# A graph-attention layer with its edge mask ANDed in 32-bit words instead of 16-bit words

## The chip, the cores and the metric

The kernel runs on one core of a Trainium2 chip. The metric is the device time of one execution in microseconds (us); the time given for a kernel is the median of its runs. The kernel before took 1771.53 us (three runs, 1768.88 to 1774.29).

## The reference

x has 8192 rows of 128 numbers, adj is an 8192 x 8192 matrix of zeros and ones. With n = 8192, 4 heads and 32 numbers a head:

```python
h = jnp.maximum(_layernorm(x), 0.0)
h = (h @ W).reshape(n, heads, head_dim)
src = jnp.einsum('nhd,d->nh', h, a[:head_dim, 0])
dst = jnp.einsum('nhd,d->nh', h, a[head_dim:, 0])
e = src[:, :, None] + dst.T[None, :, :]
e = jnp.where(e > 0, e, ALPHA * e)            # ALPHA = 0.2
e = jnp.where(adj[:, None, :] > 0, e, NEG_INF)
attn = jax.nn.softmax(e, axis=-1)
out = jnp.einsum('nhm,mhd->nhd', attn, h).reshape(n, 128)
out = (out - mu) / jnp.sqrt(var + 1e-05) * gamma + beta   # mu, var over a row
return x + out
```

## The kernel before, in words

The exponential of a leaky ReLU of a sum splits into products of row factors and column factors, of which there are two kinds, one for src + dst > 0 and one for the rest. So the attention sum over the neighbours m of a row n becomes two masked sums: one over all neighbours, and one over the neighbours with src + dst below zero. Both masks hold only zero and one value each, and TensorE multiplies them as 8-bit floats with prepared weights (an fp16 pair, high and low part, of the factor times h, and of the factor alone, for each head). The row factors (`coefs`) are applied to the sums at the end.

A start-up of some 140 us normalises x, makes h, src, dst and the weights. Then the main loop runs 512 steps t, 8 blocks of 1024 rows (`BI`) by 64 tiles of 128 columns (`NT`). The 128 partitions are the columns m of a tile, the free dimension holds the rows n of the block. In each step:

- VectorE (`signs`, L718) and ScalarE (L879) compare src with -dst for the 4 heads and write the comparison bytes of the step to `below`, 4 heads x 1024 bytes a partition. VectorE takes one head in even steps and two in odd ones, ScalarE the others. `below` has 4 slots (`DEEP`).
- every second step VectorE converts one unit of the adjacency matrix, 8 KB a partition that was loaded by DMA, to bytes (`edges`, L709). The SP queue transposes them by DMA, two rows packed into one 16-bit number, into `edge_cols` (L386, through the view `cols16`).
- VectorE ANDs the edge bytes of the step, repeated for the 4 heads, with the comparison bytes (`masks`, L732) and writes `maskB`, which has 3 slots (`NMASK`). This is one instruction for the 4 heads. It waits for the comparison bytes of both engines, for TensorE to have used the slot, and every eighth step for four transposes.
- TensorE goes through the 8 row tiles of the block (`products`): one matmul with the edge bytes as the stationary matrix (L979) and five with the masks of the 4 heads (L984 four times, L985). Each row tile has its own PSUM bank, in which it sums over the 64 steps.

At the end of a block VectorE multiplies the 8 banks by `coefs` (L754) and adds up their parts (L740), adds beta to the residual rows (`add_beta`, L762), and normalises the rows in two halves of eight stages (`finish_rows`, L774 to L790), one stage after each AND of the next block's first steps. The order of the work on each engine is the order of the code; semaphores join the engines. The views of the three operands of the AND are made in L225 to L228. The next line after the wait for the slots is the AND:

Of the kernel before, what the change touches and what calls it, by code (L numbers as in the profile page):

```python
# [9 lines left out]
def bass_gat_preln_kernel(nc, x, adj, W, a, gamma, beta, out):  # L10
# [20 lines left out]
    fp8 = mybir.dt.float8e4  # L31
    u16 = mybir.dt.uint16
    u8 = mybir.dt.uint8
    ALU = mybir.AluOpType
    ACT = mybir.ActivationFunctionType
    AX = mybir.AxisListType

    P = 128
    N, F = x.shape
    HD = a.shape[0] // 2  # L40
    H = W.shape[1] // HD
# [18 lines left out]
    BI = IB * P  # L60
# [10 lines left out]
    DEEP = 4  # L71
    NMASK = 3
# [11 lines left out]
    with ctx:  # L84
        def sb(name, shape, dt):
            return ctx.enter_context(nc.sbuf_tensor(name, shape, dt))
# [14 lines left out]
        edge_cols = sb("edge_cols", [P, 2, GJ, BI], fp8)  # L101
        below = sb("below", [P, DEEP, H, BI], fp8)
        maskB = sb("maskB", [P, NMASK, H, BI], fp8)
# [119 lines left out]
        FULL = H * 4 - 1  # L223
        acc = [bank[i][:, 0:FULL * HA].rearrange("p (m c) -> p m c", c=HA) for i in range(IB)]
        cols16 = edge_cols[:, :, :, :].bitcast(u16)  # L225
        below8 = below[:, :, :, :].bitcast(u8)
        below16 = below[:, :, :, :].bitcast(u16)
        maskB16 = maskB[:, :, :, :].bitcast(u16)  # L228

        sd_dram = nc.dram_tensor("sd_scratch", [2 * H, N], fp32, kind="Internal").ap()  # L230

# [101 lines left out]
        def over(ap, n):  # L333
            return ap.unsqueeze(len(ap.shape)).broadcast_to(list(ap.shape) + [n])

        def rstd_rows(step, buf):

            mv, lnst = buf["mv"], buf["lnst"]
            step(nc.gpsimd.tensor_tensor(lnst[:, 0], mv[:, :, 1], epsc[:, 0:GIB], ALU.add))
            return lambda: nc.gpsimd.tensor_tensor(lnst[:, 1], lnst[:, 0], mhalf[:, 0:GIB], ALU.pow)  # L340

        def layernorm_rows(v, step, buf, half, rstd_ready):

            feat, mv, lnst = (buf[k] for k in ("feat", "mv", "lnst"))
            step(v.tensor_tensor(feat, feat, over(mv[:, :, 0], F), ALU.subtract))
            rstd_ready()
            step(v.tensor_tensor(feat, feat, over(lnst[:, 1], F), ALU.mult))
            step(v.tensor_tensor(feat, feat, gam[:, :].unsqueeze(1).broadcast_to([P, GIB, F]), ALU.mult))
            step(v.tensor_tensor(feat, feat, bet[:, :].unsqueeze(1).broadcast_to([P, GIB, F]), ALU.add))
            return lambda: v.tensor_tensor(buf["yout"], feat, buf["x_res"][:, half], ALU.add)  # L350
# [170 lines left out]
        def _(dve):  # L521
# [137 lines left out]
            with dve.If(takes > 0):  # L659
# [62 lines left out]
                def masks(t):  # L722

                    group, j = divmod(t, GJ)
                    if j == 0:
                        for g in range(GR):
                            dve.wait_ge(edges_turned[g], 16 * (group + 1))
                    if t >= NMASK:
                        dve.wait_ge(masks_used, t - NMASK + 1)
                    dve.wait_ge(signs_made, t + 1)  # L730
                    dve.wait_ge(below_made, t + 1)
                    nc.vector.tensor_tensor(maskB16[:, t % NMASK], below16[:, t % DEEP],  # L732
                                            cols16[:, group % 2, j].unsqueeze(1).broadcast_to([P, H, BI // 2]),
                                            ALU.bitwise_and).then_inc(masks_made, 1)

                def add_parts(b, it):
# [62 lines left out]
                for t in range(STEPS):  # L799
                    b, k = divmod(t, NT)  # L800
                    if t + 1 < STEPS:
                        signs(t + 1)
                    if t % 2 == 0 and t // 2 + AHEAD_U < UNITS:
                        edges(t // 2 + AHEAD_U)
                    masks(t)
                    if b > 0:
                        if k == 0:
                            copy_sums(b - 1)
                        if k == 1:
                            add_beta(b - 1)  # L810
                        if 2 <= k < 10:
                            finish_rows(b - 1, 0, k - 2)
                        if 11 <= k < 19:
                            finish_rows(b - 1, 1, k - 11)
# [200 lines left out]
```

## Time and profile before

| | |
|---|---|
| median of three runs | 1771.53 us |
| profiled execution | 1768.23 us, span 1766.6 us |
| TensorE matmuls busy | 1601.0 us, 91% |
| TensorE weight loads busy | 1493.0 us, 85% |
| VectorE busy | 1620.9 us, 92% |
| ScalarE busy | 1419.9 us, 80% |
| the ANDs of L732 | 623.1 us in 512 instructions |
| granted TensorE clock, mean | 0.968 of full speed |

The profiled execution is a single one, with its own time; the span is its part from the first to the last instruction. Busy times of one engine can overlap slightly, since the next instruction of VectorE may be listed as started before the one ahead of it is listed as ended. A wait is put down to what came last.

### The profile page before, as it was taken

The page shows a single profiled execution, that of the slowest core. Times are in us where ns is not written, and L with a number is a line of the kernel's source. Part 1 is how long each engine was busy: PE and PEld are TensorE (multiplying, and loading weights), DVE is VectorE, ACT ScalarE, POOL GpSimd, SP SyncE. Part 2 cuts the span into 40 slices and gives each one's busy share as a digit, 9 for nine tenths or more (in the row PEclk, how much of TensorE's full clock was granted, in tenths as well). Part 3 has the DMA queues.
Part 4 walks back from the last instruction along what each step waited for, and adds up shares of the span by engine and source line. Part 5 has one row for each costly group of instructions (what it writes and reads, how often), then busy time and mean ns, then how long its engine had stood idle before and what let it go on. Part 6 is the DMA issues. An engine that isn't in the chain of part 4 may idle for free. (4 is left out here: it accounts for less than half of the span.)

```text
span 1766.6 us, 55928 instructions
## 1 busy us (share of the span) xinstructions
PE 1601.0 (91%) x25159; PEld 1493.0 (85%) x25159; DVE 1620.9 (92%) x2228; ACT 1419.9 (80%) x1414; POOL 76.9 (4%) x82
## 2 busy tenths in 40 slices
PE   5708999999998999999998999999998999989994
PEld 5707899889997899889997899888997899979994
DVE  6578799999999999999999999999999999999896
ACT  6457789689896898789996799778996899879890
POOL 4000000010000000010000000000000100000000
PEclk9758999999999999999999999999999999999997
DMA  3328999799997999899996989879987989878940
GB/s 100 117 74 245 240 225 244 183 248 240 235 215 181 268 234 233 204 233 242 240 216 183 265 222 232 224 202 242 239 221 197 255 216 236 225 191 210 238 125 14
DMA packets 370864, 369.00 MB, mean 209 GB/s; under 512 B 275520, under 2 KB 300992, under 8 KB 370624
## 3 DMA queue, kind: packets, MB, share of 16 engines
q1 hardware_dynamic: 369584, 364.89, 81.4%
q8 instruction: 198, 3.24, 0.8%
q10 hardware_dynamic: 1040, 0.52, 0.1%
q14 instruction: 42, 0.34, 0.1%
HBM read 293.80 MB, written 4.46 MB: 169 GB/s over the span
## 5 line engine op out<-in xcount | busy, mean ns | idle before, releaser
L984 PE MATMUL psum<-weights,maskB 128*128 128x132 f16 (+1 forms) x16384 | 1513.8, 217 | 0.0
L984 PEld LDWEIGHTS psum<-weights,maskB 128*128 128x128 fp8e4 x16384 | 1265.6, 96 | 93.0
L979 PE MATMUL psum<-weights,edge_cols 128*128 128x264 f16 x4096 | 1145.5, 280 | 51.4 <-DVE maskB L732 50.5
L879 ACT ACTIVATE below<-s_first,steep 128x1024 fp8e4<-128x1024 f32 x640 | 679.6, 1137 | 127.2 <-DVE maskB L732 122.8
L879 ACT ACTIVATE below<-hbig,steep 128x1024 fp8e4<-128x1024 f32 x640 | 679.8, 1137 | 121.6 <-DVE maskB L732 117.0
L985 PE MATMUL psum<-weights,maskB 128*128 128x33 f16 x4096 | 743.7, 182 | 0.0
L732 DVE TENSOR_TENSOR maskB<-below,edge_cols 128x2048 uint16<-128x2048 uint16 x512 | 623.1, 1217 | 78.2 <-PE psum L985 31.7
L979 PEld LDWEIGHTS psum<-weights,edge_cols 128*128 128x128 fp8e4 x4096 | 403.6, 99 | 60.1 <-DVE maskB L732 59.3
L985 PEld LDWEIGHTS psum<-weights,maskB 128*128 128x128 fp8e4 x4096 | 402.6, 98 | 0.0
L709 DVE TENSOR_SCALAR region<-region 128x2048 uint8<-128x2048 f32 x256 | 312.9, 1223 | 10.8 <-DMA region<-in_adj_dram 10.7
L718 DVE TENSOR_SCALAR below<-s_first,negd 128x1024 uint8<-128x1024 f32 x384 | 274.8, 743 | 0.0
L718 DVE TENSOR_SCALAR below<-hbig,negd 128x1024 uint8<-128x1024 f32 x384 | 274.4, 742 | 0.0
L511 POOL TENSOR_TENSOR hbig<-hbig,epsc 128x4 f32<-128x4 f32 x16 | 17.0, 1060 | 1635.9 <-DVE hbig L784 1635.9
L977 PE MATMUL psum<-mean_rows,tiny 128*128 128x132 bf16 x128 | 19.1, 233 | 63.0 <-DVE maskB L732 51.4
L977 PEld LDWEIGHTS psum<-mean_rows,tiny 128*128 128x128 bf16 x128 | 7.9, 99 | 66.7 <-issue 51.6
L754 DVE TENSOR_TENSOR scaled_sums<-psum,coefs 128x495 f32<-128x495 f32 x64 | 42.4, 672 | 14.3 <-PE psum L985 7.7
L868 ACT ACTIVATE weights<-maskB 128x528 f32 x32 | 19.9, 654 | 23.3 <-DVE maskB L671 23.3
L513 POOL TENSOR_TENSOR hbig<-hbig,mhalf 128x4 f32<-128x4 f32 x16 | 38.6, 2411 | 1.3
L917 PE MATMUL psum<-below 128*128 128x128 f32 x128 | 32.1, 344 | 4.1 <-ACT sd L841 4.1
L832 ACT ACTIVATE weights<-weights,below 128x128 f32<-128x128 f32 x64 | 25.3, 487 | 10.2 <-POOL below L484 10.2
L917 PEld LDWEIGHTS psum<-below 128*128 128x128 f32 x128 | 22.0, 215 | 5.5 <-issue 5.5
L740 DVE TENSOR_TENSOR hbig<-scaled_sums 128x264 f32<-128x264 f32 x64 | 26.4, 423 | 0.0
(84 smaller groups left out, 319.4 us busy)
## 6 DMA issues: line engine op xcount, KB each, us to landing
region<-in_adj_dram SPq DMA_DIRECT2D x256, 1024.0 KB, 8.1
s_first<-sd_scratch SPq DMA_DIRECT2D x4, 2048.0 KB, 10.6
hbig<-sd_scratch SPq DMA_DIRECT2D x4, 2048.0 KB, 9.7
edge_cols<-region SPq DMA_TRANSPOSE x256, 7.9
hbig<-in_x_dram SPq DMA_DIRECT2D x8, 512.0 KB, 7.6
out_dram<-hbig SPq DMA_DIRECT2D x16, 256.0 KB, 4.2
weights<-in_x_dram SPq DMA_DIRECT2D x7, 512.0 KB, 7.3
weights<-in_x_dram ACTq DMA_DIRECT2D x1, 512.0 KB, 4.6
```

The costliest lines, as they stand in the source:

```text
L513: nc.gpsimd.tensor_tensor(row_rstd, row_var, mhalf[:, 0:HB], ALU.pow).then_inc(rows_step, 1)
L709: nc.vector.tensor_scalar(rows8[:, u % NROW], adj_in[:, u % NADJ], 0.0, MINUS, ALU.is_gt, ALU.mult).then_inc(edges_made, 1)
L718: last = nc.vector.tensor_scalar(below8[:, t % DEEP, h], s_rows[b % 2][:, h], negd[:, k:k + 1, h], PLUS, ALU.is_lt, ALU.mult)
L732: nc.vector.tensor_tensor(maskB16[:, t % NMASK], below16[:, t % DEEP], cols16[:, group % 2, j].unsqueeze(1).broadcast_to([P, H, BI // 2]), ...
L740: nc.vector.tensor_tensor(sums[:, it].rearrange("p h k c -> p h (k c)"), parts[:, :, 0], parts[:, :, 1], ALU.add).then_inc(parts_added, 1)
L754: nc.vector.tensor_tensor(scaled_sums[:, it % 2, 0:FULL], acc[it], over(coefs[:, b * IB + it, 0:FULL], HA), ALU.mult).then_inc(acc_copied, 1)
L879: last = nc.scalar.activation(below[:, t % DEEP, h], s_rows[b % 2][:, h], ACT.Sigmoid, bias=steep[:, k:k + 1, h], scale=-STEEP, saturate=F ...
L917: nc.tensor.matmul(ph[t // 4][:, (t % 4) * F:(t % 4 + 1) * F], hnT[:, st % 2, t], Wsb, start=True, stop=True)
L977: nc.tensor.matmul(acc[it][:, m::4], tiny[:, :], mean_rows[:, :, :], start=m == 0, stop=False, skip_group_check=True)
L979: nc.tensor.matmul(acc[it][:, ::2], edge_cols[:, group % 2, j, cols], w[:, 0:4 * H:2], start=False, stop=False, skip_group_check=True)
L984: last = nc.tensor.matmul(acc[it][:, parts], mB, w[:, parts], start=False, stop=False, skip_group_check=True)
L985: last = nc.tensor.matmul(acc[it][:, FULL - 2], mB, w[:, FULL], start=False, stop=False, skip_group_check=True)
```

## The change

The AND's three operands are viewed as 32-bit unsigned words instead of 16-bit ones. The instruction covers the same bytes with half as many elements: 4 heads of 256 words in place of 4 heads of 512. The 16-bit view of `edge_cols` stays for the DMA transposes.

```diff
--- before.py
+++ after.py
@@ -31,6 +31,7 @@
     fp8 = mybir.dt.float8e4
     u16 = mybir.dt.uint16
     u8 = mybir.dt.uint8
+    u32 = mybir.dt.uint32
     ALU = mybir.AluOpType
     ACT = mybir.ActivationFunctionType
     AX = mybir.AxisListType
@@ -223,9 +224,10 @@
         FULL = H * 4 - 1
         acc = [bank[i][:, 0:FULL * HA].rearrange("p (m c) -> p m c", c=HA) for i in range(IB)]
         cols16 = edge_cols[:, :, :, :].bitcast(u16)
+        cols32 = edge_cols[:, :, :, :].bitcast(u32)
         below8 = below[:, :, :, :].bitcast(u8)
-        below16 = below[:, :, :, :].bitcast(u16)
-        maskB16 = maskB[:, :, :, :].bitcast(u16)
+        below32 = below[:, :, :, :].bitcast(u32)
+        maskB32 = maskB[:, :, :, :].bitcast(u32)
 
         sd_dram = nc.dram_tensor("sd_scratch", [2 * H, N], fp32, kind="Internal").ap()
 
@@ -729,8 +731,8 @@
                         dve.wait_ge(masks_used, t - NMASK + 1)
                     dve.wait_ge(signs_made, t + 1)
                     dve.wait_ge(below_made, t + 1)
-                    nc.vector.tensor_tensor(maskB16[:, t % NMASK], below16[:, t % DEEP],
-                                            cols16[:, group % 2, j].unsqueeze(1).broadcast_to([P, H, BI // 2]),
+                    nc.vector.tensor_tensor(maskB32[:, t % NMASK], below32[:, t % DEEP],
+                                            cols32[:, group % 2, j].unsqueeze(1).broadcast_to([P, H, BI // 4]),
                                             ALU.bitwise_and).then_inc(masks_made, 1)
 
                 def add_parts(b, it):
```

The order of the instructions on the five engines is the same as before, and so are all waits; lines below the diff have moved down by one or two. On VectorE, in the middle of the first group of eight steps (`maskB` is the mask, `below` the comparison bytes, `region` the edge bytes before their transpose), the kernel before has:

```order
L718 TENSOR_SCALAR below<-s_first,negd 128x1024
L732 TENSOR_TENSOR maskB<-below,edge_cols 128x2048 [waits below_made,signs_made,masks_used]
L718 TENSOR_SCALAR below<-s_first,negd 128x1024 x2
L709 TENSOR_SCALAR region<-region 128x2x1024 [waits edges_turned2,adj_loaded1]
L732 TENSOR_TENSOR maskB<-below,edge_cols 128x2048 [waits below_made,signs_made,masks_used]
```

and the changed kernel, at the same place:

```order
L720 TENSOR_SCALAR below<-s_first,negd 128x1024
L734 TENSOR_TENSOR maskB<-below,edge_cols 128x1024 [waits below_made,signs_made,masks_used]
L720 TENSOR_SCALAR below<-s_first,negd 128x1024 x2
L711 TENSOR_SCALAR region<-region 128x2x1024 [waits edges_turned2,adj_loaded1]
L734 TENSOR_TENSOR maskB<-below,edge_cols 128x1024 [waits below_made,signs_made,masks_used]
```

Nothing has moved; the AND has 1,024 elements a partition instead of 2,048.

## Rows read from the trace of the kernel before

**Rows 1.** The page: busy us, share of the span, instructions.

```profile
PE 1601.0 (91%) x25159; PEld 1493.0 (85%) x25159; DVE 1620.9 (92%) x2228; ACT 1419.9 (80%) x1414; POOL 76.9 (4%) x82
```

**Rows 2.** The page: the chain that ended last, by line.

```profile
DVE hbig L790 0%; DVE hbig L787 0%; POOL hbig L513 0%; DVE hbig L781 0%; DVE hbig L774 0%; DVE hbig L778 0%; DVE hbig L784 0%; DVE hbig L776 0%; DVEq L84 0%; POOL hbig L511 0%; POOLq L506 0%
```

**Rows 3.** List of waits: engine line <- for whom: us, times, longest us.

```profile
PE psum L977 <- DVE maskB L732: 51.4, 1, 51.4
PE psum L979 <- DVE maskB L732: 50.5, 46, 3.9
DVE maskB L732 <- PE psum L985: 31.7, 62, 2.4
DVE maskB L732 <- DMA edge_cols<-region: 29.2, 14, 3.6
...
PE psum L977 <- DVE scaled_sums L754: 11.6, 28, 0.5
```

**Rows 4.** Windows of one block: us, each engine's busy us.

```profile
core 0: us, PE busy (x) PEld busy (x) DVE busy (x) ACT busy (x) POOL busy (x), PEclk, DMA share, GB/s
...
345.00:410.00 65.00, 59.25 (x920) 54.34 (x918) 64.53 (x101) 50.30 (x48) 7.26 (x4) 0.97 0.94 233
410.00:536.00 126.00, 126.00 (x2063) 118.38 (x2061) 118.16 (x132) 116.37 (x110) 0.00 (x0) 1.00 0.95 231
```

**Rows 5.** TensorE's timeline: start us, us, instruction; eight tiles apart.

```profile
439.81 0.28 PE L979 MATMUL psum<-weights,edge_cols 128*128 128x264 f16 x1
...
442.74 0.28 PE L979 MATMUL psum<-weights,edge_cols 128*128 128x264 f16 x1
```

**Rows 6.** VectorE's timeline in the middle of a block.

```profile
820.80 1.22 DVE L732 TENSOR_TENSOR maskB<-below,edge_cols 128x2048 uint16<-128x2048 uint16 x1
821.93 1.41 DVE L718 TENSOR_SCALAR below<-hbig,negd 128x1024 uint8<-128x1024 f32 x2
...
824.39 1.22 DVE L732 TENSOR_TENSOR maskB<-below,edge_cols 128x2048 uint16<-128x2048 uint16 x1
...
829.79 1.22 DVE L732 TENSOR_TENSOR maskB<-below,edge_cols 128x2048 uint16<-128x2048 uint16 x1
```

**Rows 7.** TensorE's timeline: first and last wait for a mask in a block.

```profile
346.95 0.29 PE L979 MATMUL psum<-weights,edge_cols 128*128 128x264 f16 x1 [1.83 <-DVE maskB L732]
...
409.68 0.29 PE L979 MATMUL psum<-weights,edge_cols 128*128 128x264 f16 x1 [0.41 <-DVE maskB L732]
```

**Rows 8.** Windows, the ANDs of L732 alone: us, busy us (count).

```profile
345.00:410.00 65.00, 24.32 (x20) 0.97 0.94 233
```

**Rows 9.** Lines 732 and 762: duration ns min/median/max.

```profile
L732 DVE TENSOR_TENSOR maskB<-below,edge_cols x512: 1204/1216/1227, 139.7 to 1733.9; 128x2048 uint16<-128x2048 uint16 x171
...
L762 DVE TENSOR_TENSOR hbig<-hbig,bet x8: 1214/1218/1221, 346.8 to 1748.7; 128x1024 f32<-128x1024 f32 x8
```

**Rows 10.** Groups: names, shapes, count | busy us, mean ns | idle before.

```profile
L732 DVE TENSOR_TENSOR maskB<-below,edge_cols 128x2048 uint16<-128x2048 uint16 x512 | 623.1, 1217 | 78.2 <-PE psum L985 31.7 <-DMA edge_cols<-region 29.2 <-issue 12.4
...
L718 DVE TENSOR_SCALAR below<-s_first,negd 128x1024 uint8<-128x1024 f32 x384 | 274.8, 743 | 0.0
...
L740 DVE TENSOR_TENSOR hbig<-scaled_sums 128x264 f32<-128x264 f32 x64 | 26.4, 423 | 0.0
...
L774 DVE TENSOR_TENSOR hbig<-hbig 128x528 f32<-128x528 f32 x16 | 11.2, 700 | 0.1
...
L762 DVE TENSOR_TENSOR hbig<-hbig,bet 128x1024 f32<-128x1024 f32 x8 | 9.7, 1218 | 0.0
```

**Rows 11.** VectorE's timeline around an addition of beta.

```profile
345.68 1.21 DVE L732 TENSOR_TENSOR maskB<-below,edge_cols 128x2048 uint16<-128x2048 uint16 x1
346.81 1.22 DVE L762 TENSOR_TENSOR hbig<-hbig,bet 128x1024 f32<-128x1024 f32 x1
347.94 1.41 DVE L718 TENSOR_SCALAR below<-hbig,negd 128x1024 uint8<-128x1024 f32 x2
```

## The prediction

> **What bounds the kernel now.** I read the page's busy shares first. TensorE's matmuls are busy 91% of the span, its weight loads 85%, VectorE 92%, ScalarE 80% [rows 1]: two engines share the lead, so the shares alone do not say which one a shorter instruction on VectorE would help. The chain that ended last does not help here: it reaches back only some 7 us, through the last normalisation, and holds no AND [rows 2]. So I went to the list of waits [rows 3]. The main loop's own waits are small in both directions: TensorE waited 50.5 us in 46 places for the AND of line 732, and the AND waited 31.7 us for TensorE to free a mask buffer and 29.2 us for a transpose to land. Another 51.4 us is one wait for the first mask, which ends a start-up of loads, and 11.6 us is TensorE waiting for its accumulators to be copied out.
>
> The windows of one block, cut in two, show who leads when [rows 4]. From 345 to 410 us VectorE is busy 64.53 of 65 us and TensorE 59.25; from 410 to 536 us TensorE is busy all 126.00 us and VectorE 118.16. The instructions say the same. In the second part TensorE starts an L979 matmul every 0.366 us (439.81 to 442.74 is eight of them, one for each row tile), so one step of eight costs 2.93 us [rows 5]. VectorE's pattern repeats every two steps: two ANDs, three sign comparisons and one edge conversion, 5.40 us (824.39 to 829.79), or 2.70 us a step [rows 6]. VectorE then has 0.23 us a step to spare. In the first part it also carries the copying out of the last block's sums and their normalisation, and there it is late: TensorE waits for a mask at 346.95 us, after the sums, and the last such wait of this block ends at 409.68 us [rows 7]. There are 20 ANDs in that part [rows 8]. Seven of the eight blocks have such a stretch (the first has no block before it), so about 140 of the 512 ANDs lie on the path, and the other 372 have 0.23 us each of cover.
>
> **The change, part by part.** It removes and adds no instruction, no wait and no buffer. The bytes of the three operands are the same: 4,096 a partition read from the comparison bytes, 1,024 read four times over from the edge bits, 4,096 written. Only the view differs: 1,024 elements of 32 bits in place of 2,048 of 16 bits. The DMA transposes still write through the 16-bit view. So the whole sum is 512 times the difference of one AND, as far as it lies on the path.
>
> The 16-bit AND took 1204 to 1227 ns, median 1216 [rows 9], mean 1217 [rows 10]. What a 32-bit AND of two tensors takes, no row shows, since the kernel has none. The nearest row is very near in shape: line 762 adds beta to the residual rows, two 4-byte tensors in SBUF of 1,024 elements, one of them a row that is repeated by a step of zero, written to SBUF. It took 1214 to 1221 ns, mean 1218 [rows 9, 10]. Two sizes of 4-byte two-tensor instructions give the rate: 1,024 elements 1218 ns and 528 elements 700 ns [rows 10], so (1218 - 700) / 496 = 1.044 ns an element and 700 - 528 x 1.044 = 149 ns beside it. The 16-bit AND spends 1217 - 149 = 1068 ns on 2,048 elements, 0.52 ns an element. Two 16-bit elements pass in the time of one 4-byte element. What VectorE does for two tensors thus goes by 32-bit words already, and the halving of the count is paid back by the doubling of the time for one.
>
> An instruction's duration is not yet what the next one pays. Successive VectorE rows overlap: the AND at 820.80 is followed at 821.93, 1.13 us later, though it is listed with 1.22 us [rows 6]. Line 762, started at 346.81, is followed at 347.94, also 1.13 us, by the same kind of comparison [rows 11]. So the overlap too is the same. It is also no matter of a quiet memory: that row ran among TensorE, ScalarE and DMA work.
>
> The unknown cost bounded from both sides: below, a 4-byte instruction of 1,024 elements at two an element time, as line 718 with its single tensor input has it, 743 ns [rows 10], a gain of 474 ns; above, each 32-bit word taken as two of the 4-byte steps, 149 + 2,048 x 1.044 = 2287 ns, a loss of 1070 ns. I take 1218 ns, line 762's, because it shares everything but the type and the operation. The difference is +1 ns. On the path 140 x 1 ns = 0.1 us; the other 372 are hidden under TensorE's 2.93 us a step. If the cover were gone it would be 0.5 us. The profiled execution took 1768.23 us, 1766.6 of it the span; the sum gives 1768.3. The median of the three timed runs is 1771.53, 3.3 us above the profiled execution, and the runs lie between 1768.88 and 1774.29. I forecast that median: **1771.5 us**.
>
> The Trainium skill's page "VectorE: DVE Perf Modes", section "The perf-mode tier table", says that an instruction of two tensors reaches twice the base rate with 16-bit data and only the base rate with 4-byte data; the rates above, 0.52 and 1.044 ns, agree. By its figures (1224 ns for 2,048 16-bit elements, its 4-byte formula (N+151)/0.96 giving 1224 ns for 1,024) the difference would be nothing, an estimate.
>
> **Rivals.** First, *the words pass at two per step*, which is what the change would want: the AND falls to 743 ns. VectorE would be ahead of TensorE nearly everywhere. Of the 50.5 us that TensorE waits at L979 [rows 3] the seven waits behind the copying of sums would stay in part: 1.83 us each [rows 7] less the 0.47 us that the AND loses, 1.36 x 7 = 9.5 us. The rest, 41 us, goes; the 11.6 us for the sums, the start-up and the tail behind the last matmul stay. 1771.5 - 41 = 1730.5 us. For it speaks line 718, where 1,024 4-byte elements take 743 ns; against it that this line reads one tensor, and that none of the two-tensor rows of 4-byte data (264, 528 and 1,024 elements) [rows 10] goes faster than one element in 1.04 ns. Chance 0.05. The Trainium skill has a sentence on this side, on the same page in the section "The TRN2 errata": bf16 data reinterpreted as INT32 halves a copy's time. Taken over to the AND it would give this case; no two-tensor row here bears it out.
>
> Second, the slower side: *the 32-bit AND loses its overlap with the next instruction*. The place is the hand-over from each AND to the comparison or edge conversion behind it. Now 1.217 us listed cost 1.13; without the overlap each AND costs 0.085 us more. Under the 0.23 us of cover the 372 hide it; the 140 on the path pay 12 us: 1771.5 + 12 = 1783.5 us. It decides from 5.3 / 140 = 38 ns an AND, where 0.3% is reached. For it speaks only that no row has raw 32-bit integers; against it that line 762 keeps the overlap. Chance 0.06, with other small fixed costs of the integer form in it.
>
> Third, *each word costs two steps*, the upper bound: +1.07 us on 512 ANDs is 548 us, less the 78.2 us that VectorE idles before them [rows 10]: about 470 us, 2240 us. VectorE would be the bound in every step (5.40 + 2.14 = 7.54 against 5.86 us for two). Chance 0.01.
>
> That the change does not do what it says can hardly be: the instruction built for the AND has 1,024 elements in place of 2,048, in the same order and with the same waits.
>
> **How the numbers follow.** About 0.3% (5.3 us) is what a measurement of this kernel can tell from no change. No change has a chance of 0.87, the words at two per step 0.05, a fixed cost more 0.06, two steps 0.01; the last 0.01 goes to something small that makes it faster. Faster 0.06, same 0.87, slower 0.07. The three runs already spread by 0.15% to either side, and a row's scatter of 12 ns on 140 ANDs is 1.7 us; I take 1765.5 to 1777.5, which leaves out the rivals and some of the scatter.
>
> **What would show it.** The row of the AND should read 128x1024 uint32, 512 instructions, 1210 to 1225 ns; 740 ns would show the first rival, 1217 ns with 1.22 us from start to start the second. VectorE's busy time should stay at 1621 us within 5, its period of two steps at 5.40 us, and TensorE's wait for the AND near 50 us. A mean below 1150 or above 1260 ns, or a time outside the range with an unchanged AND, would make the prediction wrong.

## The result, and the profile after

The changed kernel takes 1773.36 us (median of 20 runs, 1765.36 to 1777.5) and the kernel before 1769.37 us (20 runs beside them, 1763.39 to 1774.29). The ratio is 1.0022, with a 95% interval of 1.0011 to 1.0032: four microseconds slower, with an interval that leaves out 1. The forecast was no change.

The profile of the changed kernel shows no four microseconds where the change was made. Its page, the row of busy times (us, share of the span, instructions):

```profile
PE 1608.9 (91%) x25159; PEld 1500.2 (85%) x25159; DVE 1621.1 (92%) x2228; ACT 1419.9 (80%) x1414; POOL 74.7 (4%) x82
```

VectorE is busy 1621.1 us against 1620.9 [rows 1]. The groups of VectorE's instructions (shapes, count | busy us, mean ns of one | idle before), and the range of the AND (min/median/max ns, first and last start):

```profile
L734 DVE TENSOR_TENSOR maskB<-below,edge_cols 128x1024 uint32<-128x1024 uint32 x512 | 623.0, 1217 | 78.0 <-DMA edge_cols<-region 34.0 <-PE psum L987 29.6 <-issue 11.2
...
L720 DVE TENSOR_SCALAR below<-s_first,negd 128x1024 uint8<-128x1024 f32 x384 | 274.8, 743 | 0.0
...
L764 DVE TENSOR_TENSOR hbig<-hbig,bet 128x1024 f32<-128x1024 f32 x8 | 9.7, 1217 | 0.0
```

```profile
L734 DVE TENSOR_TENSOR maskB<-below,edge_cols x512: 1205/1216/1226, 141.6 to 1735.5; 128x1024 uint32<-128x1024 uint32 x171
```

The AND now reads 128x1024 uint32, and it takes 1217 ns on average, 1205 to 1226, as the 16-bit one did with 1217 and 1204 to 1227 [rows 9, 10]. The list of waits (who, for whom: us, times, longest):

```profile
PE psum L979 <- DVE maskB L734: 52.2, 1, 52.2
...
PE psum L981 <- DVE maskB L734: 43.6, 43, 3.9
DVE maskB L734 <- DMA edge_cols<-region: 34.0, 16, 4.4
DVE maskB L734 <- PE psum L987: 29.6, 62, 2.4
```

TensorE waits 43.6 us for the AND in the loop, where it waited 50.5 [rows 3]; that is less, not more. (Six more traces of the two kernels, from the experiments below, have 47.8 to 51.7 us.) The windows of one block, and VectorE's timeline in the middle of another (start us, us, instruction):

```profile
345.00:410.00 65.00, 59.69 (x924) 54.75 (x925) 64.96 (x102) 50.28 (x48) 6.12 (x4) 0.97 0.94 232
410.00:536.00 126.00, 126.00 (x2060) 118.31 (x2058) 117.93 (x131) 116.43 (x110) 0.00 (x0) 1.00 0.96 230
```

```profile
825.13 1.21 DVE L734 TENSOR_TENSOR maskB<-below,edge_cols 128x1024 uint32<-128x1024 uint32 x1
826.26 0.73 DVE L720 TENSOR_SCALAR below<-hbig,negd 128x1024 uint8<-128x1024 f32 x1
...
830.52 1.21 DVE L734 TENSOR_TENSOR maskB<-below,edge_cols 128x1024 uint32<-128x1024 uint32 x1
```

VectorE leads the first part (64.96 of 65 us) and TensorE the second (126.00 us) as before [rows 4]. From the AND at 825.13 to the next instruction it is 1.13 us, as it was, and the pattern of two steps takes 5.39 us, against 5.40 [rows 6]. Some 300 ANDs of a trace are followed directly by a comparison or an edge conversion. In each of the eight traces of the two kernels (four of either form, six of them from the experiments below) the median of the time from the start of such an AND to the start of the next instruction is 1135 or 1136 ns.

So where are the profile's own 1.6 us (span 1768.2 against 1766.6)? From the first AND to the last it is 1735.5 - 141.6 = 1593.9 us, and it was 1733.9 - 139.7 = 1594.2 [rows 9]. The loop is the same within 0.3 us. From the last AND to the end it is 32.7 us in both. The first AND starts 1.9 us later, in a start-up in which the change touches nothing.

### The profile page after: what moved, and what is told of

It is laid out like the page before. It is cut to its first block and busy times, and to the rows that moved or that the text cites. A ratio compares the mean times of both kernels' runs of the same rounds, so it can differ in the third digit from the quotient of the medians.

```text
span 1768.2 us, 55928 instructions
## 1 busy us (share of the span) xinstructions
PE 1608.9 (91%) x25159; PEld 1500.2 (85%) x25159; DVE 1621.1 (92%) x2228; ACT 1419.9 (80%) x1414; POOL 74.7 (4%) x82
## 5 line engine op out<-in xcount | busy, mean ns | idle before, releaser
L981 PE MATMUL psum<-weights,edge_cols 128*128 128x264 f16 x4096 | 1147.9, 280 | 44.6 <-DVE maskB L734 43.6
L881 ACT ACTIVATE below<-hbig,steep 128x1024 fp8e4<-128x1024 f32 x640 | 679.8, 1136 | 120.4 <-DVE maskB L734 116.0
L734 DVE TENSOR_TENSOR maskB<-below,edge_cols 128x1024 uint32<-128x1024 uint32 x512 | 623.0, 1217 | 78.0 <-DMA edge_cols<-region 34.0
L919 PEld LDWEIGHTS psum<-below 128*128 128x128 f32 x128 | 23.2, 226 | 4.8 <-issue 4.8
```

The source lines that it names most:

```text
L734: nc.vector.tensor_tensor(maskB32[:, t % NMASK], below32[:, t % DEEP], cols32[:, group % 2, j].unsqueeze(1).broadcast_to([P, H, BI // 4]), ...
L881: last = nc.scalar.activation(below[:, t % DEEP, h], s_rows[b % 2][:, h], ACT.Sigmoid, bias=steep[:, k:k + 1, h], scale=-STEEP, saturate=F ...
L919: nc.tensor.matmul(ph[t // 4][:, (t % 4) * F:(t % 4 + 1) * F], hnT[:, st % 2, t], Wsb, start=True, stop=True)
L981: nc.tensor.matmul(acc[it][:, ::2], edge_cols[:, group % 2, j, cols], w[:, 0:4 * H:2], start=False, stop=False, skip_group_check=True)
```

## The experiments

Theory A: the 32-bit AND costs something real, which its listed duration hides. Theory B: the 0.22% is no property of the change, but of how far two comparisons, or two loadings of one kernel, differ. Theory C: the change costs TensorE some of its clock in the main loop. Theory D came with the traces: the runs' spread arises in the start-up, from the moment at which TensorE's clock rises.

### The same two kernels again

No edit: the kernel before against itself, and the changed kernel again.

> The kernel before, word for word, timed against itself. The changed kernel came out at 1.0022 of the kernel before (interval 1.0011 to 1.0032, 20 runs each), though its AND took the same 1217 ns. Theory A (the 32-bit form costs something real that the listed duration hides): this run is at 1.000, interval within 0.999 to 1.001. Theory B (the 0.22% is the order in which kernels are run, or the chip's drift between them): this run too is off 1.000 by about 0.2%.

> The changed kernel again. Theory A: ratio 1.002 again, 1773 us against 1769. Theory B: a ratio anywhere from 0.998 to 1.002, like the kernel before against itself. Theory C (TensorE's clock: more stretches at half clock in the main loop, 9 in the changed kernel's trace against 5): ratio 1.002, and again more stretches at half clock in its trace than in that of the kernel before run beside it.

The kernel before against itself came out at 0.9999 (0.9987 to 1.0012), median 1771.95 us. The changed kernel came out at 0.9990 (0.9977 to 1.0002), 1770.47 us, 1.5 us less. The kernel before was at 1773.72 us here, 4.35 us above its 1769.37 in the first comparison, while the changed kernel was at 1773.36 there. So the kernel before moves from one comparison to the next by as much as the first comparison's difference. How far it differs from itself within one comparison is asked again below. These two runs point different ways: 0.9999 is what theory A expected of the first, where theory B had expected it off by some 0.2%, and the changed kernel's 0.9990 is not the 1.002 that it expected of the second. (A ratio here is not the quotient of the two medians, which would be 0.9990 and 0.9982; the two measures differ by some 0.1%. The ANDs had a median of 1226 ns in both traces of this comparison, in the 16-bit and in the 32-bit form, and 1216 to 1218 in the other traces of the two kernels; from start to start it was 1135 ns here too.)

On theory C: the records of the granted clock show stretches at half clock between the first and the last block, 5 in the trace of before and 9 in that of after. The second traces have 5 (16-bit) and 5 (32-bit), the third ones 8 and 7, the fourth ones 7 and 6. In the trace of after they add up to 37.5 us and in that of before to 20.5 us, and yet the loop took 1593.9 and 1594.2 us. The mean granted clock was 0.9673 of full speed for the changed kernel (the 20 runs of the first comparison) and 0.9674 for the kernel before (the 23 runs of this one). Theory C falls.

### Twice the AND

To put all ANDs on the path, each is followed by one more of the same kind. In the 16-bit kernel, and in the same way with `cols32` and `below32` in the changed one:

```diff
                     nc.vector.tensor_tensor(maskB16[:, t % NMASK], below16[:, t % DEEP],
                                             cols16[:, group % 2, j].unsqueeze(1).broadcast_to([P, H, BI // 2]),
-                                            ALU.bitwise_and).then_inc(masks_made, 1)
+                                            ALU.bitwise_and)
+                    nc.vector.tensor_tensor(below16[:, t % DEEP], below16[:, t % DEEP],
+                                            cols16[:, group % 2, j].unsqueeze(1).broadcast_to([P, H, BI // 2]),
+                                            ALU.bitwise_and).then_inc(masks_made, 1)
```

> The kernel before with a second 16-bit AND of the same size after each AND; it writes back into the comparison bytes of the step, which nobody reads again, so the output stays the same. VectorE bounds every step: 5.40 + 2 x 1.135 = 7.67 us for two steps against TensorE's 5.86, so about 581 us more less some 75 us of idle time: 2275 us. It is the measure for the next run; all theories say the same of it.

> The changed kernel with a second 32-bit AND after each, in the same way. All 1,024 ANDs lie on the path instead of some 140. Theory A (a cost that the listed duration hides and that made the 4 us): 28 ns an AND if on 140 of them, so 29 us more than the 16-bit pair, 1.3%; 8 ns an AND if on all 512, so 8 us more, 0.35%. Theory B (the 0.22% was the state of the runs and not the change): equal to the 16-bit pair within 3 us, and the period of two steps equal within 0.01 us.

The 16-bit pair took 2254.91 us (ratio 1.273, 1.2711 to 1.275), the 32-bit pair 2254.76 us (1.2717, 1.2695 to 1.274). Both are some 20 us below what I had worked out. The page of the 16-bit pair has VectorE busy for 2192.0 us of 2253.1, so its busy time rose by 571.1 us and not by 581, and its idle time fell by 84.6 us and not by 75. The groups of ANDs and two neighbours on the timeline, first the 16-bit pair:

```profile
L735 DVE TENSOR_TENSOR below<-below,edge_cols 128x2048 uint16<-128x2048 uint16 x512 | 621.2, 1213 | 0.0
L732 DVE TENSOR_TENSOR maskB<-below,edge_cols 128x2048 uint16<-128x2048 uint16 x512 | 621.2, 1213 | 3.2 <-DMA edge_cols<-region 3.2
```

```profile
1000.98 1.21 DVE L732 TENSOR_TENSOR maskB<-below,edge_cols 128x2048 uint16<-128x2048 uint16 x1
1002.11 1.22 DVE L735 TENSOR_TENSOR below<-below,edge_cols 128x2048 uint16<-128x2048 uint16 x1
```

and the 32-bit pair:

```profile
L737 DVE TENSOR_TENSOR below<-below,edge_cols 128x1024 uint32<-128x1024 uint32 x512 | 620.8, 1213 | 0.0
L734 DVE TENSOR_TENSOR maskB<-below,edge_cols 128x1024 uint32<-128x1024 uint32 x512 | 620.8, 1212 | 3.2 <-DMA edge_cols<-region 3.2
```

```profile
1001.17 1.21 DVE L734 TENSOR_TENSOR maskB<-below,edge_cols 128x1024 uint32<-128x1024 uint32 x1
1002.31 1.21 DVE L737 TENSOR_TENSOR below<-below,edge_cols 128x1024 uint32<-128x1024 uint32 x1
```

Of the 78 us that VectorE idled before its ANDs 3.2 are left, so nearly all of the 1,024 ANDs stand on the path, where I had counted some 140. The medians differ by 0.15 us, that is 0.15 ns an AND. The interval of each ratio is some 3.5 us to either side, so that the difference is good to about 5 us or 5 ns an AND; theory A needs 8 ns on each of 512 (8 us here), or 28 on each of 140 (29 us). The spans of the two profiled executions agree, 2253.1 and 2253.3 us. From start to start it is 1.13 us and 1.14 us. This decides against theory A, and against the rival of the prediction that the overlap is lost.

### A third and a fourth time

> The changed kernel a third time; the second time it was 0.9990 of the kernel before (0.9977 to 1.0002), the first time 1.0022. Theory A: 1.002. Theory B: within 0.998 to 1.002 with no fixed sign, and the kernel before's own median moves by as much between comparisons (1769.4 and 1773.7 us so far).

> The kernel before against itself once more, the measure for the changed kernel beside it. Theory A: 1.000. Theory B: within 0.998 to 1.002, so that a single comparison of 0.2% proves nothing if this one strays as far.

> The changed kernel a fourth time, on whatever chip comes. So far it was 4.0 us above the kernel before in the first comparison, then 1.5 and 1.6 us below the same kernel before run as an experiment beside it. Theory A (a real 0.22%): 1.002. Theory B (no difference): within 2 us of the next run.

> The kernel before against itself once more, the measure for the run ahead of it. Theory B: within 0.998 to 1.002; if it strays from 1 by more than its interval again, the interval of one comparison is narrower than what two loadings of one kernel differ by.

| comparison | kernel before (the measure) | 16-bit as an experiment | 32-bit as an experiment |
|---|---|---|---|
| first | 1769.37 | | 1773.36: 1.0022 (1.0011 to 1.0032) |
| again | 1773.72 | 1771.95: 0.9999 (0.9987 to 1.0012) | 1770.47: 0.9990 (0.9977 to 1.0002) |
| third | 1773.25 | 1770.81: 0.9985 (0.9972 to 0.9998) | 1769.22: 0.9984 (0.9971 to 0.9998) |
| fourth | 1770.64 | 1773.49: 1.0020 (1.0004 to 1.0035) | 1770.51: 1.0009 (0.9995 to 1.0024) |

The third column is one kernel against itself, and in two of three cases its interval leaves out 1, once on either side; the fourth time it stands at 1.0020, nearly as far off as the changed kernel was the first time. Beside the 16-bit kernel run in the same comparison, the 32-bit one was 1.5, 1.6 and 3.0 us lower by the medians, and 0.0009, 0.0001 and 0.0011 by the ratios. That is within the scatter, but three times out of three it is not theory A's sign. Whether the kernel against itself strays with each loading, with the order of the kernels or with something else, no run here tells apart.

### Where the spread arises

The first AND of the traces starts anywhere from 136.0 to 143.1 us. The two ends, the AND's row of the changed kernel the second time and of the kernel before the third time:

```profile
L734 DVE TENSOR_TENSOR maskB<-below,edge_cols x512: 1216/1226/1295, 136.0 to 1731.8; 128x1024 uint32<-128x1024 uint32 x171
```

```profile
L732 DVE TENSOR_TENSOR maskB<-below,edge_cols x512: 1207/1217/1227, 143.1 to 1738.5; 128x2048 uint16<-128x2048 uint16 x171
```

From the first to the last AND these are 1595.8 and 1595.4 us; the start-ups differ by 7.1. TensorE's clock rises at different moments in them. In the first of the two its transposed products of the start-up turn from 0.77 to 0.47 us at 22 us:

```profile
21.43 0.78 PE L919 MATMUL psum<-below 128*128 128x128 f32 x2
...
22.71 0.47 PE L919 MATMUL psum<-below 128*128 128x128 f32 x2
...
24.94 1.07 PE L907 MATMUL psum<-ident,weights 128*128 128x128 f32 x8
```

and in the second at 38 us, with the transposes of ahead at 1.95 in place of 1.07 us:

```profile
34.60 0.77 PE L917 MATMUL psum<-below 128*128 128x128 f32 x2
...
35.46 1.95 PE L905 MATMUL psum<-ident,weights 128*128 128x128 f32 x8
...
38.46 0.47 PE L917 MATMUL psum<-below 128*128 128x128 f32 x2
```

The durations show the lower of the clock's two levels (1.2 and 2.4 GHz) up to there and the full one from there. The record of the granted clock has its first entry at just that moment, at 22.2 and at 38.1 us, at full; ahead of it there is none, and the views print 1.00, so that the mean granted clock does not see this loss. In the second trace TensorE was busy all 18.00 us from 20 to 38 us, and its clock stayed at the lower level all the same.

The eight traces of the two kernels fall in line. With the first entry at 22.2, 22.9 and 23.2 us the first AND starts at 136.0, 139.5 and 139.7 us; with it at 30.1 to 31.1 us, in four traces, at 141.5 to 141.7 us; with it at 38.1 us, at 143.1 us. The trace of before is the one at 23.2 us and that of after one at 30.1 us, which fits the 1.9 us between them. This goes together; that the one causes the other is argued. The next edit makes TensorE busy while it waits for its first data:

```diff
             nc.tensor.transpose(pmisc[:, 0:F], Wsb, ident[:, :]).then_inc(wt_turned, 1)
+            for _i in range(10):
+                nc.tensor.transpose(bank[7][:, 0:P], ident[:, :], ident[:, :])
...
             nc.tensor.matmul(pmisc[:, F:F + 2 * H], WT, Asd, start=True, stop=True).then_inc(wa_made, 1)
+            for _i in range(36):
+                nc.tensor.transpose(bank[7][:, 0:P], ident[:, :], ident[:, :])
```

> The kernel before with 46 extra TensorE transposes of the identity into a PSUM bank that is not in use, while TensorE waits for data in the first 16 us (10 behind line 893, 36 behind line 896). In the six traces so far of either form the first AND starts between 136.0 and 143.1 us, and the earlier TensorE's transposes and matmuls of the start-up turn fast (0.47 in place of 0.77 us at line 917; from 22 to 38 us), the earlier it starts. Theory D (the runs' spread, and with it the 0.22%, comes from when TensorE's clock rises in the start-up, which the AND cannot touch): TensorE is fast from 16 us on, the first AND starts at 136 us or before, the time falls by 4 to 8 us to about 1766, ratio 0.996 to 0.998. Rival E (the spread arises in the main loop): the ratio stays within 0.001 of 1.

> The changed kernel with the same extra transposes. Theory D: the same time as with the 16-bit AND within 0.1%, and 4 to 8 us less than the kernel before. Theory A (the 32-bit form costs 0.22%): 4 us more than with the 16-bit AND.

Both were slower than the kernel before, which had 1773.32 us here: 1776.56 us (1.0021, 1.0005 to 1.0037) with the 16-bit AND and 1776.59 us (1.0020, 1.0005 to 1.0035) with the 32-bit one. Theory D's expectation failed, and so did that of rival E, a ratio within 0.001 of 1; that the two forms are equal, to 0.03 us, held. TensorE's timeline, the AND's row and a wait of the 16-bit one:

```profile
16.00 1.06 PE L909 MATMUL psum<-ident,weights 128*128 128x128 f32 x8 [3.22 <-ACT weights L832]
18.99 1.97 PE L909 MATMUL psum<-ident,weights 128*128 128x128 f32 x8 [1.93 <-ACT weights L832]
```

```profile
L732 DVE TENSOR_TENSOR maskB<-below,edge_cols x512: 1210/1217/1227, 141.7 to 1745.1; 128x2048 uint16<-128x2048 uint16 x171
```

```profile
DVE maskB L732 <- issue: 22.1, 10, 5.0
```

The extra work did bring the clock up: its record is at full from 10.1 us, and the transposes at 16.00 took 1.06 us. But the extra transposes had ended at 12.8 us, TensorE idled 3.22 us ahead of those at 16.00, and the record falls to half at 17.0 us for 13.7 us; the next transposes, behind another 1.93 us of idling, took 1.97 us again. The clock is at full for good from 30.6 us, as in four of the traces without the extra work, and the first AND starts at 141.7 us, as in those. So the edit did not give theory D its test: the clock was no earlier at full for the work that counts. What was not expected is the loop: from first to last AND it is 1603.4 us here and 1601.3 with the 32-bit AND, against 1593 to 1597 in all eight traces without the extra transposes, though no instruction of the loop was changed. The trace of the 16-bit one is of the slowest of its twelve runs (1779.5 us), and the medians differ from the kernel before's by 3.2 us alone, so the size is not settled. Part of it is in waits of the AND that the profile puts down to nobody, 22.1 and 17.2 us against 11.0 to 13.6 us in the eight. The cause stays open.

The same with 110 more transposes behind the wait for `tiny_made`, ahead of the first step:

```diff
                 pe.wait_ge(tiny_made, 4)
+                for _i in range(110):
+                    nc.tensor.transpose(bank[5][:, 0:P], ident[:, :], ident[:, :])
```

> The kernel before with the transposes of the start-up and 110 more between the sum of h and the first step of the main loop (from about 115 to 135 us, when TensorE waits for the first mask). The loop then starts at full clock: its first ones of the L979 matmuls took up to 435 ns against 278. The gain is at most some 4 us of TensorE at half clock, and less where VectorE leads; 0 to 3 us less than with the first transposes alone.

> The changed kernel with both sets of extra transposes. Theory D: equal to the 16-bit AND with both sets within 0.1%. Theory A: 4 us more.

These took 1779.64 us (1.0029, 1.0012 to 1.0046) and 1779.03 us (1.0042, 1.0024 to 1.0059), slower still, where 0 to 3 us less than with the first transposes alone was expected. Warming TensorE up in this way gains nothing here. By the medians the 32-bit form is 0.6 us lower and by the ratios it is 0.0013 higher; with intervals of 0.0017 to either side that is no difference.

### The AND on bytes

The same operands again, viewed as bytes (`maskB8` and `cols8` are such views, made like the others):

```diff
-                    nc.vector.tensor_tensor(maskB16[:, t % NMASK], below16[:, t % DEEP],
-                                            cols16[:, group % 2, j].unsqueeze(1).broadcast_to([P, H, BI // 2]),
+                    nc.vector.tensor_tensor(maskB8[:, t % NMASK], below8[:, t % DEEP],
+                                            cols8[:, group % 2, j].unsqueeze(1).broadcast_to([P, H, BI]),
```

> The AND on 8-bit elements, 4,096 a partition, the same 4,096 bytes. Reading 1 (VectorE passes a 32-bit word of two tensors per step whatever the elements in it): 1217 ns again and no change of time. Reading 2 (two 16-bit elements pass together, but an 8-bit one costs a whole step like a 32-bit one): 149 + 4096 x 1.044 = 4425 ns an AND, 3.21 us more each; VectorE bounds every step, 5.40 + 2 x 3.21 = 11.82 us for two, and the time is about 1771 + 512 x 3.21 - 75 = 3340 us. I hold reading 2 for likelier, since the conversion of edges to bytes and the comparisons go by their count of elements.

3310.83 us (ratio 1.8699, 1.8653 to 1.8745), 29 us below what reading 2 gave. The AND's group:

```profile
L732 DVE TENSOR_TENSOR maskB<-below,edge_cols 128x4096 uint8<-128x4096 uint8 x512 | 2259.8, 4414 | 3.2 <-DMA edge_cols<-region 3.2
```

4414 ns, where reading 2 gave 4425. The same bytes cost 4414 ns as 4,096 elements of 8 bits, 1217 ns as 2,048 of 16 bits and 1217 ns as 1,024 of 32 bits. An 8-bit element of this AND takes (4414 - 149) / 4096 = 1.04 ns, as long as a 32-bit one; of the three sizes only 16-bit elements go in pairs.

## Why the prediction was right and wrong

**Who leads, and how many ANDs count.** Right, as the windows show. The count of 140 was not measured, and the result does not hang on it: with nearly all 1,024 of the doubled kernels on the path no difference appears either.

**The cost of one AND.** Right to a nanosecond: 1217 against the 1218 taken from line 762. The row of an addition in fp32 with the same shape was a good stand-in for an AND of integers, the overlap with the next instruction included. The sentence that VectorE "thus goes by 32-bit words already" was too wide: the same 1,024 words as 4,096 bytes took 4414 ns. What was right is only that a 32-bit element and a pair of 16-bit ones take the same time. The Trainium skill's page "VectorE: DVE Perf Modes", section "The perf-mode tier table", has 16-bit data of two tensors at twice the base rate and 4-byte data at the base rate, and the traces agree with 0.52 and 1.04 ns an element.

**The rivals.** Words at two per step: the AND would have taken 743 ns and took 1217. Two steps a word: it would have taken 2287 ns. The lost overlap: from start to start it stayed at 1.13 us. All three are ruled out by the rows of after. The sentence on reinterpreting a copy as INT32 (the Trainium skill, "VectorE: DVE Perf Modes", section "The TRN2 errata") does not carry over to this instruction of two tensors, which took 1217 ns in either form; no run here has the copy.

**The number.** The change was 4 us, 1.0022 with an interval that leaves out 1, where I forecast none; the 1773.36 us lie within the stated 1765.5 to 1777.5. That the forecast of 1771.5 is only 1.9 us off is in part luck: it started from the three runs' median, which is 2.2 us above the 1769.37 of the 20. The sum had 0.1 us for the change, where the first comparison measured 4.0. The step that failed is the last one, "About 0.3% (5.3 us) is what a measurement of this kernel can tell from no change", and with it the sum's lack of any term beside the AND. An interval of 0.1% to either side told 0.22% from no change. I read the noise off the spread of three runs, which averages out over 20, and so passed over what does not: the difference of one and the same kernel from itself within a comparison. It measured -0.01%, -0.15% and +0.20% in three cases, the last two beyond their intervals. A first comparison at +0.22% is of that size. The cause of these differences is not settled; the later comparisons ran on four chips, one each, and the chip of the first is not on record. The start-up varies by 7.1 us between traces with the rise of TensorE's clock, and in the traces of before and after it holds the whole difference, but these are single executions, and no experiment showed that it moves the medians: the one that should have steadied it did not. What is shown is that the 32-bit AND is not the cause: repeated beside the 16-bit kernel the median was 1.5 to 3.0 us lower, with the extra transposes 0.03 us higher and 0.6 lower, and with every AND doubled and on the path 0.15 us lower, all within the scatter; and from the AND to the next instruction it is 1135 or 1136 ns in both forms.

## What to carry to other kernels

Viewing the same bytes as wider elements pays only where VectorE passes the wider element in less than proportionally more time: for this AND of two tensors it pays from 8 to 16 bits (4414 to 1217 ns here) and not from 16 to 32. Look for a row with the same count and width, whatever its operation, and read its duration and the start of the next instruction. Before a difference of 0.2% is explained, run the kernel before against itself as an experiment more than once: here that gave 0.9999, 0.9985 and 1.0020.

## What was not expected of the hardware

TensorE's clock rose at moments from 22 to 38 us in executions of nearly the same instructions, once after 18 us in which TensorE was never idle, and the first AND moved with it from 136.0 to 143.1 us. And with 46 extra transposes in the first 13 us the main loop, which begins some 130 us later, took 1603.4 and 1601.3 us in the two traces against 1593 to 1597 in eight without them, for which no row names a cause; the medians of the whole kernel rose by 3.2 us.
